# A chain of recurrent, attention and expert layers: the experts' gates, their PSUM banks, attention's order, and how X is read

### What does this kernel compute?

```python
# first experts: top 2 of 8 by probability, then a softmax over the two probabilities
logits = einsum('BSD,DE->BSE', x, router)
probs = softmax(logits)
weights, indices = top_k(probs, 2)
norm_weights = softmax(weights)
...
fuse = silu(gating) * up          # all 8 experts are computed for every token
out = sum over experts of (fuse @ down) * full_weights
# second experts: the two largest probabilities divided by their sum,
# with a ninth expert that all tokens share
...
# RNNs: a GRU over 128 steps (h @ U_z, h @ U_r, (r * h) @ U), and two LSTMs
xW = einsum('ntd,dg->tng', x, Wx) + b
preact = xw_t + prev_h @ Wh       # 128 steps, each of 32 rows
# attention: 16 heads of 8, with a bucketed relative bias, over 128 positions
```

### What was edited?

- `gru_inputs_pe`, `lstm_inputs_pe`: the moving operand `X` is read in the order in which it lies in memory (rows outside, times inside), and the result is written to PSUM through a view with the same order. Before, the read was rearranged (times outside) and the write contiguous.
- Gates, first experts: units 0 and 1 as before; units 2 to 7 get their logits in beats 12 to 17 and go through one set of operations of 24 columns of 8 in place of six sets of 4. The softmax over two probabilities is a tanh of half their difference.
- Gates, second experts: the two largest are taken from the logits, with no exponential, sum or division; the weights are the same tanh.
- Second banks: a beat without an LSTM step (`alone`) takes banks 0 and 4 when its number is odd, so gating and up products alternate between two pairs of banks; silu stands earlier in ScalarE's order in those beats.
- Attention: the value product moves from 4 slots ahead to 2; the highest parts of q and k are stored to DRAM before GpSimd has split them; the first four units take their zero rows from a memset and not from a transfer; the second LSTM's weights are loaded after the first two units' transfers.

```diff
-A_LEAD, A_PROJ, A_VAL, A_TURN, A_OUT = 15, 31, 4, 5, 12
+A_LEAD, A_PROJ, A_VAL, A_TURN, A_OUT = 15, 31, 2, 5, 12
@@ gru_inputs_pe
-        xq = self.X[:, :, 8 * g + odd:8 * g + 8:2].rearrange("p b s -> p s b")
+        xq = self.X[:, :, 8 * g + odd:8 * g + 8:2]
...
-            mm(e, P, self.gw[:, w, :], xq, False, False)
+            mm(e, P.rearrange("p s b -> p b s"), self.gw[:, w, :], xq, False, False)
@@ route_units, route_parts
+        return [] if not li and u > 2 else range(2, 8) if not li and u == 2 else [u]
...
+        o = 0 if li or u < 2 else 4 * (u - 2)
+        return slice(o, o + 4)
@@ lstm_inputs_pe
-        xq = self.X[:, :, 4 * q:4 * q + 4].rearrange("p b s -> p s b")
+        xq = self.X[:, :, 4 * q:4 * q + 4]
...
-            mm(e, B3[:, :, g, :] if g < 3 else B1[:, :, 0, :], self.lw[:, g, :], xq, False, False)
+            P = B3[:, :, g, :] if g < 3 else B1[:, :, 0, :]
+            mm(e, P.rearrange("p s b -> p b s"), self.lw[:, g, :], xq, False, False)
@@ route_exp_act, route_tanh_act
-    def route_exp_act(self, e, li, u, x):
-        e.wait_ge(*self.at("m.dve", ("sub", "q")[x], li, u))
-        r = self.rt[("pr", "q1")[x]]
-        act(e, r, r, ACT.Exp).then_inc(*self.inc("m.act", "ex", li, u, x))
+    def route_exp_act(self, e, li, u):
+        pr, = self.route_tiles(li, u, "pr")
+        e.wait_ge(*self.at("m.dve", "sub", li, u))
+        act(e, pr, pr, ACT.Exp).then_inc(*self.inc("m.act", "ex", li, u))
+
+    def route_tanh_act(self, e, li, u):
+        q1, = self.route_tiles(li, u, "q1")
+        e.wait_ge(*self.at("m.dve", "q", li, u))
+        act(e, q1, q1, ACT.Tanh, scale=0.5).then_inc(*self.inc("m.act", "th", li, u))
@@ route_top_dve: sum, reciprocal and product only for li == 0
+        if li == 0:
+            e.wait_ge(*at("m.act", "ex", li, u))
+            then(e, red(e, m1, pr, ALU.add), n, "sum", li, u)
...
@@ route_weight_dve
+        e.wait_ge(*at("m.act", "th", li, u))
+        ts(e, m1, q1, -0.5, ALU.mult, 0.5, ALU.add)
+        then(e, ts(e, m2, q1, 0.5, ALU.mult, 0.5, ALU.add), n, "w2", li, u)
@@ alone, gate_banks
+        return k is not None and not MIX_T[li] - MIX_K[li] - 2 <= k < MIX_T[li] - MIX_K[li] + T + 1
...
+        other = lambda n: self.alone(li, n) and n % 2 == 1
+        last = [n for n in range(max(k - 3, 0), k) if other(n) == other(k)]
+        return (self.bank[0], self.bank[4]) if other(k) else (self.bank[2], self.bank[3]), last[-1] if last else None
@@ mix_pe
-                if k:
-                    e.wait_ge(*at("m.act", "si", li, k - 1))
+                (BG, BU), last = self.gate_banks(li, k)
+                if last is not None:
+                    e.wait_ge(*at("m.act", "si", li, last))
+                if li and self.alone(li, k):
+                    e.wait_ge(*at("l.act", "o", li, T - 1))
@@ attn_sp
-        e.wait_ge(*at("at.pool", "fill"))
-        e.dma_start(self.azero.rearrange("p h t -> (p h) t"), self.anT).then_inc(*dma("at.z"))
         for u in range(16):
+            if u == 2:
+                e.wait_ge(*at("at.pool", "fill"))
+                e.dma_start(self.azero.rearrange("p h t -> (p h) t"), self.anT).then_inc(*dma("at.z"))
+                self.mix_early_sp(e, 1)
...
             for i in range(2):
+                e.wait_ge(*at("at.act", "qk"[i], u))
+                for row in range((1, 3)[i]):
+                    e.dma_start(sc[i][row].rearrange("d h t -> h d t"), self.aq[i][:, 0, :]).then_inc(*dma("at.scr", u))
+            for i in range(2):
                 e.wait_ge(*at("at.pool", "qk", u, i))
-                for row, q in enumerate((0, 0, 0, 1, 1, 2) if i else (0, 1, 2)):
+                for row, q in ((3, 1), (4, 1), (5, 2)) if i else ((1, 1), (2, 2)):
                     e.dma_start(sc[i][row].rearrange("d h t -> h d t"), self.aq[i][:, q, :]).then_inc(*dma("at.scr", u))
```

More of the change, by code:

```diff
@@ L1542, in lay_moe @@
         ar = lambda *s, dt=F32: self.area(c, list(s), dt)
-        self.rt = {x: ar(128, 4, 8) for x in ("pr", "f1", "f2", "mk")} | {x: ar(128, 4) for x in ("m1", "m2", "q1", "q2")}
+        R = self.rt = {"pr": ar(128, 24, 8)}
         c[1] = 256
         self.wraw = [ar(128, 768) for _ in range(4)]
+        R["f1"], R["f2"] = ar(128, 24, 8), ar(128, 24, 8)
+        c[1] = 8752
+        R["mk"] = ar(128, 24, 8)
+        R |= {x: ar(128, 24) for x in ("m1", "m2", "q1")}
         self.wdr = [self.nc.dram_tensor(f"wdr{i}", [8, 512], F32, kind="Internal").ap() for i in range(2)]
@@ L1583, in route_beat, with route_units, route_parts @@
         return 16 * u + 16 if li else 16 * u - 15
+    def route_units(self, li, u):
+        return [] if not li and u > 2 else range(2, 8) if not li and u == 2 else [u]
+    def route_parts(self, li, u):
+        o = 0 if li or u < 2 else 4 * (u - 2)
+        return slice(o, o + 4)
     def chunk(self, t, u):
@@ L1718, in lstm_step_pe @@
                 e.wait_ge(*at("at.dve", "x", 15))
+            else:
+                e.wait_ge(*at("m.dve", "hh", 0, MIX_T[0] - 3))
             for _ in self.lstm_inputs_pe(e, li, 0):
@@ L1767, in route_logits_pe, with route_tiles @@
     def route_logits_pe(self, e, li, u):
+        first = u if li or u < 2 else 2
         if li:
             e.wait_ge(*self.at("l.pool", "h", 1, 16 * u + 15))
-        self.bank7(e, "m.dve", "pr", li, u)
+        if u == first:
+            self.bank7(e, "m.dve", "pr", li, u)
         for i in range(4):
+            o = 32 * (u - first) + 8 * i
             for q in range(4):
-                last = mm(e, self.bank[7][32 * q:32 * q + 32, 8 * i:8 * i + 8], self.G[:, :, 16 * u + 4 * i + q], self.rw[li][:],
-                          i == 0, True)
-        last.then_inc(*self.inc("m.pe", "lg", li, u))
+                last = mm(e, self.bank[7][32 * q:32 * q + 32, o:o + 8], self.G[:, :, 16 * u + 4 * i + q], self.rw[li][:],
+                          o == 0, True)
+        if li or u < 2 or u == 7:
+            last.then_inc(*self.inc("m.pe", "lg", li, first))
     def route_turn_pe(self, e, li, u):
-        e.wait_ge(*self.at("m.dve", "W", li, u))
+        e.wait_ge(*self.at("m.dve", "W", li, u if li or u < 2 else 2))
         self.bank7(e, "m.act", "WT", li, u)
+        f = self.rt["f1"][:, self.route_parts(li, u), :]
         for i in range(4):
-            last = e.transpose(self.bank[7][0:8, i * 128:i * 128 + 128], self.rt["f1"][:, i, :], self.ident[:])
+            last = e.transpose(self.bank[7][0:8, i * 128:i * 128 + 128], f[:, i, :], self.ident[:])
         last.then_inc(*self.inc("m.pe", "WT", li, u))
-    def route_exp_act(self, e, li, u, x):
-        e.wait_ge(*self.at("m.dve", ("sub", "q")[x], li, u))
-        r = self.rt[("pr", "q1")[x]]
-        act(e, r, r, ACT.Exp).then_inc(*self.inc("m.act", "ex", li, u, x))
+    def route_tiles(self, li, u, *names):
+        n = 4 * len(self.route_units(li, u))
+        return [self.rt[x][:, 0:n] for x in names]
+    def route_exp_act(self, e, li, u):
[6 more added lines that the diff above has]
+        act(e, q1, q1, ACT.Tanh, scale=0.5).then_inc(*self.inc("m.act", "th", li, u))
     def route_turn_act(self, e, li, u):
@@ L1795, in route_max_dve @@
     def route_max_dve(self, e, li, u):
-        at, inc, then, R = self.at, self.inc, self.then, self.rt
-        n, pr, m1 = "m.dve", R["pr"], R["m1"]
-        P = self.bank[7][:, 0:32].rearrange("p (i x) -> p i x", x=8)
+        at, inc, then = self.at, self.inc, self.then
+        n = "m.dve"
+        pr, m1 = self.route_tiles(li, u, "pr", "m1")
+        k = len(self.route_units(li, u)) * 4
+        P = self.bank[7][:, 0:8 * k].rearrange("p (i x) -> p i x", x=8)
         e.wait_ge(*at("m.pe", "lg", li, u))
@@ L1804, in route_max_dve @@
             then(e, e.tensor_copy(pr, P), n, "pr", li, u)
-        then(e, red(e, m1, pr, ALU.max), n, "max", li, u)
-        e.tensor_tensor(pr, pr, bc(m1, 2, 8), ALU.subtract).then_inc(*inc(n, "sub", li, u))
+            then(e, red(e, m1, pr, ALU.max), n, "max", li, u)
+            e.tensor_tensor(pr, pr, bc(m1, 2, 8), ALU.subtract).then_inc(*inc(n, "sub", li, u))
     def route_top_dve(self, e, li, u):
-        at, inc, then, R = self.at, self.inc, self.then, self.rt
+        at, inc, then = self.at, self.inc, self.then
         n = "m.dve"
[L1812 to L1820, removed]
+        pr, f1, f2, mk, m1, m2, q1 = self.route_tiles(li, u, "pr", "f1", "f2", "mk", "m1", "m2", "q1")
+        k = len(self.route_units(li, u)) * 4
+        if li == 0:
+            e.wait_ge(*at("m.act", "ex", li, u))
+            then(e, red(e, m1, pr, ALU.add), n, "sum", li, u)
+            yield
+            then(e, e.reciprocal(m1, m1), n, "rec", li, u)
+            yield
+            then(e, e.tensor_tensor(pr, pr, bc(m1, 2, 8), ALU.mult), n, "p", li, u)
+            yield
         e.wait_ge(*at("const", "rev"))
@@ L1823, in route_top_dve @@
             e.wait_ge(*at("m.pe", "WT", *((li, u - 1) if u else (0, 7))))
-        for k, (m, f, q) in enumerate(((m1, f1, q1), (m2, f2, q2))):
```

(71 more changed lines are left out.)

1 line of the change is left out of this document (removed).

### Where does the old version spend its time?

One profiled execution on the slowest core, in us unless ns is written; L12 is line 12 of the kernel. 1 busy time (PEld: TensorE's weight loads), 2 busy tenths in 40 slices (PEclk: granted clock), 3 DMA queues, 4 the chain that ended last, 5 costly groups with the idle time before them and its releaser, 6 DMA issues.

```text
span 2413.3 us, 74303 instructions
## 1 busy us (share of the span) xinstructions
PE 2102.7 (87%) x31471; PEld 1379.5 (57%) x31577; DVE 1745.7 (72%) x4002; ACT 1073.7 (44%) x2881; POOL 458.5 (19%) x793
## 2 busy tenths in 40 slices
PE   7999899889778887876999999958888799999988
PEld 5555444444455555544666666745665567777655
DVE  3444599999757788786777877626878567777776
ACT  2333245655622212215555555434444455555544
POOL 2211000000002343350011111243231111111100
PEclk9999799999878899887999999958999699999999
DMA  2000000000010000003111111035442211111111
GB/s 57 4 4 4 1 1 1 1 1 1 5 47 3 3 2 3 2 2 104 42 37 41 37 37 41 16 61 113 88 95 41 61 46 43 40 42 41 37 49 31
DMA packets 76109, 77.47 MB, mean 32 GB/s; under 512 B 15768, under 2 KB 57072, under 8 KB 74192
## 3 DMA queue, kind: packets, MB, share of 16 engines
q1 hardware_dynamic: 71872, 70.21, 11.5%
q10 hardware_dynamic: 3904, 2.49, 0.4%
HBM read 60.19 MB, written 11.82 MB: 30 GB/s over the span
## 4 chain that ended last, share of the span: by engine, by line
PE 31%; DVE 15%; ACT 6%; issue 5%; POOL 1%; DMA 1%; SPq 1%; DVEq 0%; ACTq 0%; POOLq 0%
PE B L85 30%; DVE work L2034 4%; DVE work L107 2%; ACT hr L103 2%; DVE work L2038 1%; DVE hr L2025 1%; ACT ltc L103 1%; ACT L103 1%; ACT work L103 1%; ACT catt L103 1%; DVE lpq L107 1%; DVE lth L107 1%; ACT lth L103 1%; SPq L2415 1%; DVE catt L2329 0%
## 5 line engine op out<-in xcount | busy, mean ns | idle before, releaser
L85 PE MATMUL B<-gr,wres 128*128 128x512 f32 x1248 | 379.2, 426 | 31.5 <-DVE work L107 13.6
L85 PEld LDWEIGHTS B<-gr,wres 128*128 128x128 f32 x1248 | 229.4, 193 | 114.5 <-DVE work L107 40.5
L2079 POOL COPY G<-lh 128x32 f32<-128x32 f32 x256 | 148.3, 579 | 770.9 <-DVE lh L107 770.9
L85 PE MATMUL B<-work 128*128 128x128 bf16 (+3 forms) x1408 | 265.2, 317 | 26.0 <-ACT work L103 7.0
L103 ACT ACTIVATE work<-B 128x512 f32<-128x512 f32 (+5 forms) x460 | 234.3, 526 | 109.9 <-PE B L85 50.2
L103 ACT ACTIVATE hr<-work 128x512 fp32r<-128x512 f32 x272 | 175.0, 643 | 197.8 <-DVE work L107 113.1
L85 PEld LDWEIGHTS B<-work 128*128 128x128 bf16 (+2 forms) x1408 | 144.4, 129 | 141.0 <-issue 83.1
L2025 DVE TENSOR_TENSOR hr<-work,hr 128x512 fp32r<-128x512 f32 x272 | 186.7, 686 | 35.2 <-ACT hr L103 35.1
L2034 DVE TENSOR_TENSOR work<-work 128x512 f32<-128x512 f32 x256 | 178.7, 698 | 35.8 <-ACT work L103 30.3
L107 DVE SCALAR_TENSOR_TENSOR work<-work,cw 128x512 f32<-128x512 f32 x240 | 179.1, 746 | 5.9
L85 PE MATMUL B<-hr,wres 128*128 128x512 f32 x624 | 177.8, 394 | 0.3 <-DVE hr L2025 0.3
(11 more groups left out here) (260 smaller groups left out, 3884.6 us busy)
## 6 DMA issues: line engine op xcount, KB each, us to landing
work<-wdr SPq DMA_DIRECT2D x128, 256.0 KB, 3.2
scr<-catt SPq DMA_DIRECT2D x144, 64.0 KB, 2.1
work<-scr SPq DMA_DIRECT2D x16, 384.0 KB
work<-scr SPq DMA_DIRECT2D x16, 192.0 KB
catt<-in_L_ffn_ew SPq DMA_DIRECT2D x24, 128.0 KB, 2.3
work<-scr SPq DMA_DIRECT2D x16, 128.0 KB
out<-work SPq DMA_DIRECT2D x32, 64.0 KB, 2.2
work<-in_x ACTq DMA_DIRECT2D x2, 512.0 KB, 5.4
```

Of the source, the lines that this page charges most:

```text
L85: return e.matmul(out, lhsT, rhs, start=start, stop=stop, skip_group_check=True)
L2079: e.tensor_copy(self.G[:, :, t], self.lh[:, t % 4, :]).then_inc(*inc("l.pool", "h", li, t))
```

### How fast was the old version?

| | before |
|---|---|
| time, median of 3 | 2416.14 us (2415.66 to 2423.88) |
| profiled execution | 2415.03 us, span 2413.3 us |
| PE busy | 2102.7 us (87%), 31471 instructions |
| DVE busy | 1745.7 us (72%), 4002 |
| ACT busy | 1073.7 us (44%), 2881 |
| POOL busy | 458.5 us (19%), 793 |
| chain that ended last | PE 31%, DVE 15%, ACT 6%, issue 5% |

### Did it help?

Change in run time: -3.4%.

The changed kernel takes 2335.07 us (median of 4, 2330.84 to 2345.26), against 2419.43 us for the kernel before beside it: a ratio of 0.9657, 95% interval 0.9619 to 0.9694, so 84 us or 3.4% less. The profiled execution took 2334.57 us, its span 2332.8 us.

A forecast was written before the change was run, and what follows sets the result against it. The prediction took TensorE to bound the kernel's second half (experts, LSTM, attention) as long as nothing stops it; 36 + 35 + 5 + 25 + 14 = 115 us off 2416 gave 2301 us, range 2260 to 2348.

The forecast's parts named there:

- Gates: Routing of both mixtures of experts: about 40 table loads go and small VectorE operations get fewer, 40 us less.
- The table loads: Routing's Exp brings two around each; about 40 go, 51 us of ScalarE where the LSTM's chain waits, 35 us counted.
- small VectorE operations: In the gates' work: fewer of them give 5 us.
- X in memory order: LSTM beats: two cheaper passes save 0.25 us a beat until VectorE binds, in about 150 to 200 beats, 36 us.
- The GRU: Its steps have slack for the passes over X, so a gain of 0.
- The forecast's strongest way to a slower kernel: Strided PSUM writes cost more than strided reads did, other gains hide behind VectorE: about 2435 us; slower given 0.02.
- Second banks: Beats without the LSTM fall from 2.72 to about 2.1 us, in some 43 last and 12 early ones: 25 us.
- Attention: TensorE's 1.78 us idle before value matmuls, in about half of 16 units; with earlier first transfers 14 us less.

### Why was the prediction right in its direction and range, and where its terms missed?

The forecast was 2301 us (2260 to 2348) from 2416; the kernel took 2335 us beside 2419. The gain of 84 us was about three quarters of the forecast 115. **The main cause of the measured gain is the lighter gates, and in them the exponentials that were taken out: with the old gates put back, alone, the kernel took 2397 us, 62 more; with only the Exps put back, and with them their 38 table loads, it took 2378 us, 43 more.** The second cause is the later value product in attention (24 us), the third the order in which X is read (22 us in time, of which the traces tie some 14 to 17 to it). These amounts were each taken from the finished kernel, and add up to more than 84. One reason is that the parts lean on each other: with the old gates the other parts together gave only 22 us (2419 to 2397), 20 of them lie in attention, and a unit of the first experts took 57.1 to 58.8 us, as before the change (57.5 to 58.8). So reading X in order pays once the gates are light, and hardly before. Another is that some microseconds in each are differences between executions (the stretch of attention from its first row of X to its last varied by up to 3.7 us and the stages ahead of the experts by up to 9 us with no edit in them).

**Gates, forecast 40 us.** Right in mechanism, too small. The table loads were taken as 51 us of ScalarE of which 35 count; 38 us of 49 came back in the trace. The step that was mis-sized is the small VectorE operations: forecast at 5 us; the old gates whole cost 19 us more than the Exps alone (2397 against 2378), net of the 3.5 us that the new gates' batch costs. That difference holds all of the gates' work but the Exps; most of it is VectorE's, whose busy time differs by 26 us. The forecast took TensorE for the limit of these beats. In most of the first experts' beats the limit after the change is VectorE together with ScalarE, and there a removed VectorE operation counts. (TensorE is 35% of the chain of waits there, and 47% in the second experts.) The chain of waits in a typical LSTM beat after shows it (start us, length us, what):

```profile
1355.48 0.71 DVE work L2079
...
1356.22 0.70 DVE work L2083
...
1356.94 0.38 ACT hr L103
...
1357.48 0.22 ACT ltc L103
...
1357.84 0.41 DVE hr L2070
...
1358.44 0.71 DVE work L2079
```

From one multiplication to the next it is 2.96 us, and no piece of TensorE is in it.

**X in memory order, forecast 36 us.** The pass got cheaper about as forecast (423 to 318 ns; 289 was assumed), which is 0.21 us for the two passes of a beat. What failed is the step from there to the beat. The beat was read as 3.07 us, from TensorE's starts, and was to fall by 0.25 us until a VectorE limit of 2.7 us, a plain sum of VectorE's busy time. But in those very two beats of the kernel before VectorE's multiplications stand 2.95 us apart:

```profile
1198.26 0.70 DVE L2034 TENSOR_TENSOR work<-work 128x512 f32<-128x512 f32 x1
...
1201.21 0.70 DVE L2034 TENSOR_TENSOR work<-work 128x512 f32<-128x512 f32 x1
```

So the chain through VectorE and ScalarE, 2.95 us long, set such beats already, with TensorE falling behind by 0.1 us a beat and catching up elsewhere. Beats of 2.95 us are the common ones in the first experts before and after; what got shorter are mostly the beats that held gates' work. With X read in the old order, alone, a unit of 16 beats took 50.5 us against 49.6. About 150 to 200 beats were said to gain 0.25 us each, which would be 37 to 50 us; the runs show 22 in all. The GRU was forecast at 0. Its last pass over X came 2.2 us earlier than before the change, but the marks behind it show none of that (the mixer's end 0.2 us earlier), and its gain is not clear of the differences between executions.

The forecast's strongest way to a slower kernel (2435 us) was that writes to PSUM in steps, now of 96 and of 32 words, cost more than the strided reads did. They did not. The Trainium skill (SBUF — State Buffer, the paragraph on SBUF "cachelines") says that consecutive accesses to one 16-byte line run at full bandwidth and that each access that crosses to a new line pays a penalty; by that a read in steps of 512 bytes pays on each element, and four times in a row, which are 16 bytes, pay little. The trace agrees: 423 ns against 318. The same paragraph says that any non-contiguous PSUM access slows a matmul significantly. Here the pass that writes in such steps took 318 ns (granted clock 1.00 in most of the stretch), against 289 ns (granted clock 0.90 over its stretch) for one of as many columns that writes contiguously, and was 105 ns faster than a contiguous write behind a strided read. So the strided write cost less than the strided read it replaced; what it costs by itself was not isolated.

**Second banks, forecast 25 us.** This step failed. The 0.81 us in which TensorE's weight loads waited for VectorE (its matmuls waited 0.39) were read as a bank not handed back, and the beat's floor as three VectorE operations of 0.69 us. With two pairs of banks the same wait still lasts 0.80 us (at 2297.71 us in the changed kernel). With one pair of banks in every beat, the kernel took 2341 us, 6 more, with intervals that overlap, and the last full unit without LSTM lost 1.6 us. What set those beats was the order on VectorE: product, ScalarE's copy of it, VectorE's subtraction, multiplication, product, each behind the other, 2.72 us. With the subtraction moved behind the multiplication such a beat took 2.04 us, the unit 38.9 us in place of 48.8, and the whole kernel 2305 us: 30 us less than the change as made, close to the 25 that the forecast had given to the banks; that it came close is luck, as the reason is another. The second banks were in place in that run, so it does not show that they could be left out. With the whole change units 6 and 7 of the second experts even took longer than before (with the output 98.6 against 95.1 us). 0.5 us of that lie in unit 6: there the earlier silu, which holds ScalarE's copy back until TensorE has its gating product, cost 2.2 us (50.4 against 48.2 us with one pair of banks), and the second banks gave 1.7 back. The rest, 2.8 us in unit 7 and the output, goes with the granted clock, 0.88 in this stretch against 0.97 before: two kernels with the same code there (one with the value product put back, one with the Exps) had 0.95 and took 47.7 and 48.0 us, where the changed kernel took 49.9 and the kernel before 47.1.

**Attention, forecast 14 us.** Right in mechanism, too small. With the value product back at 4 slots ahead the kernel took 2359 us, 24 more; the new order of the transfers, to which the forecast also tied its 14 us, is worth 1 to 2 us. The forecast took one wait of 1.78 us in half of the 16 units. The trace of before has 14 waits of TensorE for ScalarE's turned maxima there, 24.2 us in all; after the change its longest waits for ScalarE sum to 8.5 us, 15.7 less. The rest of the 24 us is mostly the clock, which was not in the sum: with fewer pauses the mean granted clock of the slots rose from 0.95 to 0.99 of the 2.4 GHz level, and TensorE's busy time for the same matmuls fell from 208 to 201 us. With the value product put back, both returned, 24.2 us and 0.95, and TensorE's busy time was 209 us.

**What was not in the sum.** The first unit of the first experts got 5.8 us longer, 5 of them from its first beat on (66.7 us against 61.8). The logits of units 2 to 7 now fall into six beats in a row, in the stretch where weights are being prepared too. With the old gates, whose logits are spread out, it was 63.2 us. Two rows of VectorE's timeline after, and TensorE's logits beside them:

```profile
1144.37 1.37 DVE L2079 TENSOR_TENSOR work<-work 128x512 f32<-128x512 f32 x1
...
1144.71 1.09 PE L85 MATMUL B<-rw,G 128*32 128x8 f32 x32
...
1145.77 0.69 DVE L2083 TENSOR_TENSOR work<-B,work 128x512 f32<-128x512 f32 x1
```

The multiplication took 1.37 us where it takes 0.69 elsewhere, while TensorE loads 32 tiles of `G`, whose elements lie 512 bytes apart. In the six beats with logits it took 1.18 to 1.42 us, 4 us more in all. With the old gates, where no logits run beside these multiplications, they took 0.67 to 0.69 us; and in the kernel before the one long multiplication of the stretch (1.44 us) is the one beside that kernel's only logits there.

### What carries over to other kernels?

When one engine binds a loop and two others are close, the time comes down only as far as the next chain, and that chain has to be written out, in order, with the waits between engines: the sum of an engine's busy times (2.7 us here) is not its limit (2.95 us), and the spacing of one engine's starts (3.07 us on TensorE) is not the beat if another engine's stand 2.95 us apart in the same beats. Before giving a producer a second buffer, see whether the buffer's reader is late because of the buffer or because of its own order; here moving one instruction behind its neighbour was worth 30 us on top of the second banks, and the second banks by themselves 2 to 3. A function that needs another table set costs two loads when its neighbours go on with the old one, and inside a recurrent step most of that reached the end here (38 of 49 us).

### What did the runs show of the hardware?

- An fp32 matmul pass over 128 columns (32 rows of X by 4 times): 423 ns when the innermost step of the read is 512 bytes, 318 ns when four neighbours are read in turn and PSUM is written in steps of 96 or 32 words instead.
- A table load took 1283 ns, and the next activation began 1.30 us after the load did (1392.28 to 1393.58 us). The Trainium skill (ScalarE: Activation LUTs, What ACT_TABLE_LOAD costs) gives 1283 ns for the load, with which the trace agrees, and some 1380 ns of drain beside it; here the load began 0.01 us after the activation ahead of it ended, and no drain shows.
- VectorE and ScalarE took longer beside TensorE's loads of `G` in steps of 512 bytes: 1.37 us for a VectorE operation of 0.69 us, and 1.31 us for silu, which takes 0.58 us (at 1144.37 us, both). Where no such loads ran beside them, as with the old gates, VectorE's operations took 0.67 to 0.69 us. By what path the one slows the other is not shown.
- In attention 14 pauses of TensorE, up to 2.2 us each and 24.2 us in all, went with a mean granted clock of 0.95; with 15.7 us less of them it was 0.99.
